# Tokenizer of a small vision tower: first patch chunk loaded apart, ratio terms on other engines, unread matmuls during the loads

### What does this kernel compute?

```python
def _f_noise(x):
    return jnp.sign(x) * jnp.sqrt(jnp.abs(x))

def _noisy_linear(x, w, b, sw, sb, eps_in, eps_out):
    ei = _f_noise(eps_in)
    eo = _f_noise(eps_out)
    w_n = w + sw * (eo[:, None] * ei[None, :])
    b_n = b + sb * eo
    return x @ w_n.T + b_n

x = _unfold_patches(inputs)
g = _noisy_linear(x, W1_w, W1_b, W1_sw, W1_sb, eps_in1, eps_out1)
x_gate = g * jnp.tanh(jax.nn.softplus(g))
x_inner = _noisy_linear(x, W2_w, W2_b, W2_sw, W2_sb, eps_in2, eps_out2)
x = x_gate * x_inner
x = x @ W3_w.T + W3_b
return _pos_encoding(x)
```

### Which lines change?

The patches are loaded in two parts, the first chunk in a transfer of its own. A square root on zeros stands ahead of the first wait of ScalarE. The keys' first steps and two memsets of VectorE stand ahead of the weights; the memset of wg is GpSimd's. For chunks 1 to 3 the sum e + 2 and the denominator are ScalarE's and the numerator GpSimd's; chunk 0 stays on VectorE. The copies of keys and query weights are ScalarE's, the sum of the keys GpSimd's. TensorE multiplies zeros (bf16) from the start, 14 times and then 4 times, and uses the same stream between the chunks.

```diff
-    "pat": ("pat",),
+    "pat0": ("pat0",),
+    "pat": ("pat",),
...
         @block.gpsimd
-            for c in range(4):
+            pool.memset(wg[:, :, :, :, :], 0.0).then_inc(sem("pk_zeroed"), 1)
+            def tok_numerator(c):
+                pool.wait_ge(sem("tok_plus"), 2 * c)
+                pool.tensor_tensor(gnum[:, c, :], gcap[:, c, :], gden[:, c, :], ALU.mult).then_inc(sem("tok_num"), 1)
+            def tok_tanh(c):
                 pool.wait_ge(sem("tok_rec"), c + 1)
                 pool.tensor_tensor(gact[:, c, :], gnum[:, c, :], grec[:, c, :], ALU.mult).then_inc(sem("tok_tanh"), 1)
+            tok_numerator(1)
+            tok_tanh(0)
+            tok_numerator(2)
+            tok_tanh(1)
+            tok_numerator(3)
+            tok_tanh(2)
+            tok_tanh(3)
+            pool.wait_ge(sem("kbd_ready"), 5)
+            pool.tensor_tensor(kst[:, :], kbd[:, 0:2 * KEYS], kbd[:, 2 * KEYS:], ALU.add).then_inc(sem("kbd_ready"), 1)
...
         @block.scalar
+            act.wait_ge(sem("noise_root"), 1)
+            act.activation(warmed[:, 7:8], xtall[:, 0:1], ACT.Sqrt)
             loaded(act, "eps")
...
+            def tok_plus(c):
+                act.wait_ge(sem("tok_cap"), c + 1)
+                act.activation(gden[:, c, :], gcap[:, c, :], ACT.Identity, bias=col("two")).then_inc(sem("tok_plus"), 1)
+                act.wait_ge(sem("tok_num"), c + 1)
+                act.activation(gden[:, c, :], gnum[:, c, :], ACT.Identity, bias=col("two")).then_inc(sem("tok_plus"), 1)
+            tok_exp(0)
+            tok_exp(1)
+            tok_plus(1)
+            tok_exp(2)
+            tok_plus(2)
+            tok_exp(3)
+            tok_plus(3)
+            act.wait_ge(sem("kbd_ready"), 1)
+            act.wait_ge(sem("key_turned"), 1)
+            for j in range(4):
+                act.activation(kbd[32 * j:32 * j + 32, j * KEYS:(j + 1) * KEYS], B[32 * j:32 * j + 32, 7, 0:KEYS],
+                               ACT.Copy).then_inc(sem("kbd_ready"), 1)
+            act.activation(wqc[:, :, :].rearrange("p k n -> p (k n)"), B[:, 6, :], ACT.Copy).then_inc(sem("wqc_ready"), 1)
+            act.activation(bqc[:, :], B[:, 7, KEYS:KEYS + 4], ACT.Copy).then_inc(sem("wqc_ready"), 1)
...
         @block.tensor
-            loaded(pe, "pat")
+            def zero_stream(bank, n):
+                for k in range(n):
+                    pe.matmul(B[:, bank, :], xtall[:, 0:P], xtall[:, 0:512], start=True, stop=True)
+            pe.wait_ge(sem("noise_root"), 1)
+            zero_stream(4, 14)
+            pe.wait_ge(sem("tok_weight_steps"), 2)
+            zero_stream(4, 4)
             pe.wait_ge(sem("tok_weight_steps"), 10)
+            loaded(pe, "pat0")
             for c in range(4):
+                if c == 1:
+                    loaded(pe, "pat")
...
-                idle_stream(4 + c % 2, (1, 6, 6, 4)[c])
-                pe.wait_ge(sem("tok_prod"), c + 1)
+                zero_stream(4 + c % 2, (2, 5, 5, 4)[c])
+                pe.wait_ge(sem("tok_prod"), 2 * c + 2)
...
+            pe.wait_ge(sem("wqc_ready"), 2)
             ln_tensor(pe, LN_GAU, h, "tok_h", lambda c: c + 2)
...
         @block.vector
-            tok_ratio(0)
-            tok_ratio(1)
+            tok_cap(0)
...
+            tok_cap(1)
+            tok_invert(0)
+            tok_cap(2)
+            tok_invert(1)
             tok_product(0)
             loaded(dve, "pos")
-            for c in range(2, 4):
-                tok_ratio(c)
-                tok_tokens(c - 2)
-                tok_product(c - 1)
...
+            tok_cap(3)
+            tok_invert(2)
+            tok_tokens(0)
+            tok_product(1)
+            tok_invert(3)
+            tok_tokens(1)
+            tok_product(2)
             tok_product(3)
             tok_tokens(2)
             tok_tokens(3)
```

More of the change, by code:

```diff
@@ L93 @@
                   ("res", 1), ("g", 1), ("bq", 4), ("lng", 1), ("lnb", 1), ("b1", 4), ("b2", 1), ("g1", 1),
-                  ("be1", 1), ("g2", 1), ("be2", 1), ("cls", 1), ("eps", 1),
+                  ("be1", 1), ("g2", 1), ("be2", 1), ("cls", 1), ("eps", 1), ("two", 1),
                   ("minus", ACT_B), ("restmask", 4 * HEADS), ("side", 2)):
@@ L147, in build @@
         for name, ap in I.items():
-            if name not in ("pat", "tokw", "mw1"):
+            if name not in ("pat0", "pat", "tokw", "mw1"):
                 L[name] = sb("in_" + name, list(ap.shape), ap.dtype)
@@ L160, in build @@
         qln = view(arena1, 0, 4, T)
-        L["pat"] = view(arena1, 0, 2, IMAGES * PATCHES)
+        L["pat0"] = view(arena1, 0, 2, CHUNK)
+        L["pat"] = view(arena1, 2 * CHUNK, 2, 3 * CHUNK)
         L["tokw"] = view(arena1, 2 * IMAGES * PATCHES, 2, 2, 2, P)
@@ L653, in _, with tok_exp @@
             act.activation(nsign[:, :], L["eps"][:, :], ACT.Sign).then_inc(sem("noise_root"), 1)
-            act.wait_ge(sem("noise_root"), 1)
+            act.wait_ge(sem("noise_root"), 2)
             act.activation(noise[:, :], noise[:, :], ACT.Sqrt).then_inc(sem("noise_root"), 1)
             act.wait_ge(sem("key_steps"), 2)
-            act.activation(kn[:, :], kn[:, :], ACT.Sqrt).then_inc(sem("key_norm"), 1)
+            act.activation(kn[:, :], kn[:, :], ACT.Sqrt).then_inc(sem("key_steps"), 1)
             warm(act, ACT.Exp, 7)
-            act.wait_ge(sem("tok_weight_steps"), 2)
-            for c in range(4):
+            act.wait_ge(sem("tok_weight_steps"), 10)
+            def tok_exp(c):
                 act.wait_ge(sem("tok_linear"), 2 * c + 2)
                 act.activation(gexp[:, c, :], B[:, c, 0:CHUNK], ACT.Exp, bias=bn[:, 0:1]).then_inc(sem("tok_exp"), 1)
+            def tok_plus(c):
[17 more added lines that the diff above has]
+            act.activation(bqc[:, :], B[:, 7, KEYS:KEYS + 4], ACT.Copy).then_inc(sem("wqc_ready"), 1)
             ln_scalar(act, LN_GAU)
@@ L987, in _ @@
                         last = pe.matmul(B[:, c, br * CHUNK:(br + 1) * CHUNK], wnt[:, br, k, :],
-                                         L["pat"][:, k, c * CHUNK:(c + 1) * CHUNK], start=(k == 0), stop=(k == 1))
+                                         L["pat"][:, k, (c - 1) * CHUNK:c * CHUNK] if c else L["pat0"][:, k, :], start=(k == 0), stop=(k == 1))
                     last.then_inc(sem("tok_linear"), 1)
@@ L997, in _ @@
                       start=True, stop=True)
-            pe.wait_ge(sem("key_steps"), 6)
+            pe.wait_ge(sem("key_steps"), 7)
             pe.transpose(B[:, 7, 0:KEYS], kk[:, :, :, :].rearrange("p a b c -> p (a b c)"), L["ident"][0:KEYS, 0:KEYS]) \
               .then_inc(sem("key_turned"), 1)
-            def idle_stream(bank, n):
-                for k in range(n):
-                    pe.matmul(B[:, bank, 0:CHUNK], L["w3"][:, :], L["pat"][:, 0, 0:CHUNK], start=True, stop=True)
             for c in range(4):
@@ L1343, in _ @@
             at_scores(1, 1)
-            pe.wait_ge(sem("at_vaug"), 4)
-            pe.wait_ge(sem("vaug_ones"), 1)
+            pe.wait_ge(sem("at_vaug"), 5)
             at_turn(0, 0)
@@ L1487, in _ @@
         def _(dve):
-            dve.wait_ge(sem("noise_root"), 3)
+            dve.memset(xtall[:, 0:512], 0.0).then_inc(sem("noise_root"), 1)
+            dve.memset(kbd[:, :], 0.0).then_inc(sem("kbd_ready"), 1)
+            loaded(dve, "keys")
+            dve.tensor_tensor(ksq[:, :, :], L["keys"][:, :, :], L["keys"][:, :, :], ALU.mult).then_inc(sem("key_steps"), 1)
+            dve.wait_ge(sem("key_steps"), 1)
+            dve.tensor_reduce(kn[:, :], ksq[:, :, :], AX.X, ALU.add).then_inc(sem("key_steps"), 1)
+            loaded(dve, "cols")
+            hv = h[:, :].rearrange("p (i s) -> p i s", i=IMAGES)
+            dve.tensor_copy(hv[:, :, 0:1], col("cls").unsqueeze(1).to_broadcast([P, IMAGES, 1])) \
+               .then_inc(sem("tok_h"), 1)
+            dve.wait_ge(sem("noise_root"), 4)
             dve.tensor_tensor(noise[:, :], noise[:, :], nsign[:, :], ALU.mult).then_inc(sem("noise_root"), 1)
-            dve.wait_ge(sem("noise_root"), 4)
-            loaded(dve, "cols")
+            dve.wait_ge(sem("noise_root"), 5)
             for br in range(2):
@@ L1506, in _ @@
                        .then_inc(sem("tok_weight_steps"), 1)
[L1508 to L1517, removed]
+            dve.wait_ge(sem("key_steps"), 3)
             dve.tensor_scalar(knc[:, :], kn[:, :], 1e-12, None, ALU.max).then_inc(sem("key_steps"), 1)
-            dve.wait_ge(sem("key_steps"), 3)
+            dve.wait_ge(sem("key_steps"), 4)
             dve.reciprocal(kr[:, :], knc[:, :]).then_inc(sem("key_steps"), 1)
-            dve.wait_ge(sem("key_steps"), 4)
+            dve.wait_ge(sem("key_steps"), 5)
             for d in range(2):
@@ L1528, in _, with tok_cap, tok_invert @@
             dve.wait_ge(sem("tok_weight_steps"), 2)
-            def tok_ratio(c):
+            def tok_cap(c):
                 dve.wait_ge(sem("tok_exp"), c + 1)
```

(33 more changed lines are left out.)

### Where does the old version spend its time?

One profiled execution on the slowest core, in us unless ns is written; L12 is line 12 of the kernel. 1 busy time (PEld: TensorE's weight loads), 2 busy tenths in 40 slices (PEclk: granted clock), 3 DMA queues, 4 the chain that ended last, 5 costly groups with the idle time before them and its releaser, 6 DMA issues.

```text
span 535.0 us, 10009 instructions
## 1 busy us (share of the span) xinstructions
PE 389.1 (73%) x2949; PEld 328.0 (61%) x2949; DVE 384.5 (72%) x2236; ACT 260.5 (49%) x643; POOL 110.6 (21%) x139
## 2 busy tenths in 40 slices
PE   3989998995034847483838366699899899959674
PEld 2767875894024646463737356678788767739664
DVE  3983366749999999999999999924577442863443
ACT  4244336847246665657474735600454453444342
POOL 0100000010101313130304040000745000025664
PEclk9999799959555767575656557678999899987898
DMA  7700000000000000000000000013000000031220
GB/s 267 287 2 2 0 1 1 1 2 1 1 1 2 1 2 1 1 0 0 0 0 0 0 1 2 1 21 137 1 0 1 0 1 0 3 99 54 59 50 19
DMA packets 8031, 13.68 MB, mean 26 GB/s; under 512 B 2798, under 2 KB 5802, under 8 KB 7609
## 3 DMA queue, kind: packets, MB, share of 16 engines
q1 hardware_dynamic: 6713, 10.58, 5.8%
q0 software_dynamic: 1280, 2.64, 1.9%
HBM read 11.61 MB, written 2.11 MB: 26 GB/s over the span
## 4 chain that ended last, share of the span: by engine, by line
DVE 47%; PE 37%; issue 6%; ACT 3%; DMA 3%; POOL 1%; DVEq 1%; SPq 0%; POOLq 0%; another core or an unknown queue 0%; ACTq 0%
DVE arena L1672 5%; DVE pk_iu L1686 5%; DVE pk_iu L1671 4%; DVE arena L1712 3%; PE PS L1320 3%; DVE pk_raw L1679 3%; DVE pk_raw L1663 3%; PE PS L1306 3%; PE PS L393 2%; PE PS L1459 2%; PE PS L1471 2%; DVE pk_cc L1735 2%; DVE arena L1720 2%; PE PS L1203 2%; DVE pk_c L1779 2%
## 5 line engine op out<-in xcount | busy, mean ns | idle before, releaser
L1189 PE MATMUL PS<-arena 128*128 128x48 bf16 x520 | 54.2, 283 | 61.1 <-ACT arena L801 61.1
L1189 PEld LDWEIGHTS PS<-arena 128*128 128x128 bf16 x520 | 52.7, 150 | 64.9 <-ACT arena L801 64.4
L1203 PE MATMUL PS<-wg,in_up 128*128 128x128 f32 (+1 forms) x192 | 46.1, 411 | 5.5 <-POOL wg L566 5.5
L1203 PEld LDWEIGHTS PS<-wg,in_up 128*128 128x128 f32 x192 | 40.0, 224 | 11.4 <-POOL wg L566 8.1
L797 ACT ACTIVATE arena<-eb,in_cols 128x256 bf16<-128x256 bf16 (+1 forms) x100 | 41.1, 497 | 1.9 <-DVE eb L1704 1.9
L1141 PE MATMUL PS<-kbd,qt 128*128 128x256 f32 x64 | 28.0, 613 | 9.9 <-ACT qt L704 9.9
L801 ACT ACTIVATE arena<-arena 128x256 bf16<-128x256 bf16 (+1 forms) x100 | 31.9, 404 | 0.3
L627 POOL DMA_INDIRECT arena<-scratch_dram,jfrom x16 | 17.6, 1099 | 66.5 <-DVE gparts L2056 62.0
L452 ACT ACTIVATE sq<-PS 128x260 f32<-128x260 f32 x24 | 9.2, 386 | 42.6 <-PE PS L417 41.9
L1141 PEld LDWEIGHTS PS<-kbd,qt 128*128 128x128 f32 x64 | 19.1, 314 | 15.0 <-issue 11.1
L1671 DVE FIND_INDEX8 pk_iu<-pk_raw,arena 128x8 uint32<-128x64 f32 x128 | 28.3, 221 | 0.0
(11 more groups left out here) (304 smaller groups left out, 1013.0 us busy)
## 6 DMA issues: line engine op xcount, KB each, us to landing
in_mw<-in_mw_dram SPq DMA_DIRECT2D x1, 2576.0 KB
arena<-in_mw_dram SPq DMA_DIRECT2D x1, 2048.0 KB, 7.8
arena<-in_pat_dram SPq DMA_DIRECT2D x1, 1024.0 KB, 6.0
scratch_dram<-arena SPq DMA_DIRECT2D x2, 416.0 KB
arena<-in_tokw_dram SPq DMA_DIRECT2D x1, 512.0 KB, 4.1
in_w<-in_w_dram SPq DMA_DIRECT2D x2, 256.0 KB, 3.9
in_uvw<-in_uvw_dram SPq DMA_DIRECT2D x1, 320.0 KB
in_qkv<-in_qkv_dram SPq DMA_DIRECT2D x1, 320.0 KB, 3.6
```

What stands on the lines that cost most here:

```text
L1189: last = pe.matmul(B[:, 4 + g // (n // 4), at:at + 48], bt(n)[:, k, :, :, g].rearrange("p j b -> p (j b)"), aw(n)[:, :, :, k, :].rearrange ...
L1203: last = pe.matmul(B[:, bank, 0:QUAD * n], L["up"][:, a, :], wg[:, :, 0:n, a, q], start=(a == 0 and q == 0), stop=(a == EA - 1 and q == PA ...
```

### How long did it take before?

| what | before |
|---|---|
| median of three runs | 560.45 us |
| the three runs | 560.45, 560.84, 537.57 us |
| the profiled execution, its own time | 536.86 us |
| its span | 535.0 us |
| TensorE busy (share of the span) | 389.1 us (73%) |
| VectorE busy | 384.5 us (72%) |
| ScalarE busy | 260.5 us (49%) |
| GpSimd busy | 110.6 us (21%) |
| mean granted TensorE clock | 0.793 |

### What was predicted before the run?

One serial stage up to the last token write was taken to pass its gain to the kernel: 0.5 + 2.0 + 2.4 + 2.0 - 0.9 = 6.0 us, hence 531.5 us from the lower level, range 525 to 556 us.

### Faster or slower?

Change in run time: -1.7%.

| what | before | after |
|---|---|---|
| median of ten runs | 538.16 us | 533.55 us |
| lowest to highest | 531.19 to 561.64 us | 524.93 to 557.07 us |
| ratio after to before, 95% interval | | 0.9825 [0.9765, 0.9886] |
| span of the profiled execution | 535.0 us | 524.8 us |
| VectorE busy | 384.5 us | 378.9 us |

The account below looks back on a forecast made before the run.

Parts of the forecast that it names:

- First matmul: Front end: the square-root table load of 1.28 us moves ahead of the data, credited with 0.5 us.
- First chunk: TensorE's first chunk, 3.77 us, runs like the others, 1.8 us each, if unread matmuls bring full rate: 2.0 us gained.
- Ratio's terms: Numerator to reciprocal, 0.79 us, leaves VectorE for three chunks, 2.4 us; 0.9 us taken back for hand-offs and GpSimd's work.
- Copies of keys and query weights: The copies between 28.17 and 30.17 us leave VectorE, a gain of 2.0 us.
- the way to slower: Over the last 135 us the granted clock falls from 0.91 to 0.80, costing 15 us; slower by over 2%: chance 0.12.
- Level of the time: Whole kernel: 531.5 us forecast from the lower level of earlier timings; near the upper one it would be 554 us.

### Why was the prediction right in direction and size, and what it had wrong?

The main cause is shown: the tokenizer is one serial path, and the change shortens it by 5.5 us. Its last token write starts at 26.45 us instead of 31.96 us, and against a second profile of the kernel before, the distance stays at 5.5 to 5.6 us as far as the last attention, 373.3 against 378.9 us. The forecast sum was 6.0 us. That it came so near is in part luck, as several terms were off both ways and one wait was left out.

- **First matmul, forecast 0.5 us earlier, measured 0.71 us: the reason was incomplete.** The gain was credited to the square-root table load alone, which now takes its 1.28 us at 0.73 us, ahead of the data. The Trainium skill, "ScalarE: Activation LUTs", section "What ACT_TABLE_LOAD costs", gives about 1283 ns for the load; the trace agrees at 1.28 us. But in the kernel before, the first matmul at 8.96 us was released by the patches, whose single transfer ran from 2.86 to 8.86 us, with the weights ready at 8.81 us. In the three profiles of kernels with one transfer it landed between 8.56 and 8.86 us, so by the traces an earlier load alone could have brought 0.3 us at most; the rest needed the first chunk's own transfer, which landed 4.0 us after its issue, near 6.9 us. No run parts the two.
- **First chunk, forecast 2.0 us, measured 1.78 us.** It took 1.99 us instead of 3.77 us, and the early unread matmuls do that: they took 634 ns each up to 5 us and 379 ns from 6 us on, and without them the first exponential came 3.8 us behind the first matmul again. The early matmuls alone, added to the kernel before, brought 1.50 us, since VectorE was still with the keys when the exponential was there; the change moves the keys' first steps ahead, which the forecast gave no price. Taken out of the changed kernel, the early matmuls cost 1.17 us.
- **A wait that the forecast left out: about 0.5 us.** With the patches in two parts, the second chunk waited for the second part, until 10.48 us. In two kernels whose chunks ran on (the old unread matmuls put back between the chunks, and the copies put back on VectorE), the second chunk's first step on VectorE came 4.27 us behind the first matmul, in the changed kernel 4.77 us. The second part took 5.4 to 7.5 us to land in the five profiles of kernels that split the patches, so this wait varies by execution.
- **Ratio's terms (numerator and denominator of three chunks, moved off VectorE), forecast 2.4 us less 0.9 us, so 1.5 us; measured 1.36 us.** With them back on VectorE the last token write started at 27.81 us. The nearness is partly luck: there VectorE was too busy to wait for the patches, so that the wait of 0.5 us is hidden in the 1.36 us. The 2.4 us were also too low: they are three times the last chunk's 0.79 us, and in the second chunk the same steps took 1.28 us (16.43 to 17.71 us).
- **Copies of keys and query weights, moved to ScalarE, forecast 2.0 us: mis-sized as a gain at the end.** Put back on VectorE they took the 2.01 us, and the end moved by 0.96 us: 0.65 us of the rest is the head start of that execution, and 0.39 us is time that VectorE otherwise spends waiting for TensorE's last unread matmuls. So about 1.6 us of the 2.0 us are real. Even these rest on the lighter unread matmuls between the chunks, which the forecast put at nothing: with the old ones that last wait is 1.68 us instead of 0.79 us, and the end comes about 1 us later.
- **The sum once more, as an estimate.** Counted from each kernel's first matmul and without the wait for patches, putting back costs 1.7 us (early matmuls), 1.9 us (ratio's terms) and 1.6 us (copies). With 0.7 us for the earlier first matmul that is 5.9 us, and less the wait of 0.5 us 5.4 us, against 5.5 us measured. Parts put back one at a time need not add up; here they nearly do.
- **The early matmuls bring later half-rate stretches (the way to slower, 15 us): did not come.** The last 125 us had a granted clock of 0.89, against 0.91 over the last 135 us before, and two of ten runs of the changed kernel lie in the upper level, against four of ten before.
- **Level of the time.** 531.5 us was forecast from the lower of two levels, 23 us below the upper one; the median was 533.55 us. That is luck as far as the level goes: eight of the ten runs lie in the lower one, and with six of them in the upper one the median would have been near 555 us, while the forecast range, 525 to 556 us, held both. The prediction took the levels as given. What parts them is half-rate matmuls in the last layer's attention, 25.1 us of them: from first to last score 61.6 us with the ratio's terms put back on VectorE, 36.5 us in the changed kernel. Both profiles of the kernel before ran that attention at full rate and could not show it.

The measured ratio, 0.9825, stands for 9.4 us, more than the tokenizer's 5.5 us, which are about 1% of the time. Over whole levels the kernels are 5.25 and 4.96 us apart; the rest of the ratio comes from a group of after's times near 526 us, and what splits its lower level into 526 and 534 us is open. In the first two profiles, 10.2 us apart, 2.9 us are a half-rate stretch at 54 to 61 us that the kernel before did not have when it was profiled again, and about 2 us arise behind the start of the last attention (381.3 against 373.3 us there) and were not traced further. Where such stretches fall was not controlled.

### What carries over to other kernels?

In a serial stage ahead of everything, add up what leaves the busiest engine's path and check the gain at one waypoint, here the last write of the stage; a shift that stays constant behind it is the change's, and a jump far behind it has to be shown to be. Profile the kernel before twice when the total moves by more than the edited stage does. And price moved work by what the engine does in its place: a slot of 2.01 us that leaves an engine with waits behind it brings less than 2.01 us. Where a load is split, price the wait for its second part too.

### What did the runs show of the hardware that was not expected?

Of one program, executions differ by a whole stage's clock. In the last attention the granted clock was 0.50 (1.2 GHz) or 1.00 (2.4 GHz), for about 70 us or not at all, and at half rate TensorE was busy in 35.00 of 35 us and stayed there. All eight profiles have a lull as this attention starts, in which TensorE idles some 1.4 us (0.60 of 2 us busy at 376 to 378 us with the ratio's terms put back on VectorE). In the four profiles of kernels that took 556 to 561 us the clock fell about 2 us behind the lull; in the other four it stayed at 1.00 behind the same lull (0.60 of 2 us busy at 375 to 377 us in the changed kernel). So the lull alone does not bring the fall. The Trainium skill, "TensorE: Matmul & The Clock Gate", Part 1, says that "the default state is throttled, and activity releases the throttle". The start of the kernel agrees: the unread matmuls took 634 ns each from 1.2 to 5 us and 379 ns from 6 us on, and the first chunk 1.99 us instead of 3.77 us. The attention stage does not, since TensorE worked throughout at half rate; here the measurement decides, and what releases or holds the rate there stays open.

The profile's granted clock is also 1.00 at 8 to 12 us of the kernel before, where the first chunk took 3.77 us against 1.8 us for a later one, and it is 1.00 while the unread matmuls of the changed kernel go from 634 to 379 ns. A start at half rate has to be read from the matmuls' durations.
